# Transposing the normalised tiles of z1 and h2 by DMA instead of on TensorE, in an AdaLN transformer block

**Profiler page.** One profiled execution on the slowest core, in us unless ns is written; L12 is line 12 of the kernel. 1 busy time (PEld: TensorE's weight loads), 2 busy tenths in 40 slices (PEclk: granted clock), 3 DMA queues, 4 the chain that ended last, 5 costly groups with the idle time before them and its releaser, 6 DMA issues.

```text
span 2947.0 us, 39675 instructions
## 1 busy us (share of the span) xinstructions
PE 2820.9 (96%) x13268; PEld 1329.1 (45%) x13268; DVE 1625.4 (55%) x4330; ACT 867.8 (29%) x1590; POOL 546.7 (19%) x566
## 2 busy tenths in 40 slices
PE   6556999999999999999999999999999999999999
PEld 2323444444444444444444444444444444444444
DVE  5887546464654636465563746466464646546411
ACT  4434232222323232232323223232322323232221
POOL 1262212111121211112121211112121111212111
PEclk9778999999999999999999999999999999999999
DMA  7201010010101010010201001020100101010000
GB/s 252 95 22 50 1 41 31 14 57 7 65 0 57 15 37 34 11 61 0 72 0 39 32 11 61 0 72 0 39 32 14 57 4 68 0 39 33 15 33 15
DMA packets 51032, 109.74 MB, mean 37 GB/s; under 512 B 5649, under 2 KB 6929, under 8 KB 48353
## 3 DMA queue, kind: packets, MB, share of 16 engines
q1 hardware_dynamic: 50912, 108.58, 10.5%
HBM read 74.88 MB, written 33.69 MB: 37 GB/s over the span
## 4 chain that ended last, share of the span: by engine, by line
PE 92%; DVE 5%; issue 2%; ACT 0%; POOL 0%; DMA 0%; SPq 0%; POOLq 0%; DVEq 0%; ACTq 0%
PE gate_ps L427 8%; PE gate_ps L428 7%; PE gate_ps L429 7%; PE lin_ps L429 7%; PE lin_ps L427 7%; PE lin_ps L428 7%; PE acc L450 7%; PE acc L452 7%; PE acc L451 7%; PE bank L427 7%; PE bank L429 7%; PE bank L428 7%; PE bank L470 1%; PE bank L474 1%; DVE w L652 1%
## 5 line engine op out<-in xcount | busy, mean ns | idle before, releaser
L1188 POOL TENSOR_TENSOR hl<-hid,hl 128x512 f16<-128x512 f32 x256 | 317.3, 1240 | 1841.5 <-ACT hl L1041 1841.5
L900 DVE SCALAR_TENSOR_TENSOR hid<-lin_ps,u,hid 128x512 f32<-128x512 f32 x256 | 192.1, 751 | 571.2 <-PE lin_ps L429 567.3
L427 PE MATMUL gate_ps<-h2t,w 128*128 128x512 f16 x1024 | 389.0, 380 | 8.3 <-DVE h2t L895 8.3
L428 PE MATMUL gate_ps<-h2t,w 128*128 128x512 f16 x1024 | 389.1, 380 | 0.0
L429 PE MATMUL gate_ps<-h2t,w 128*128 128x512 f16 x1024 | 389.0, 380 | 0.0
L450 PE MATMUL acc<-w2t,hl 128*128 128x512 f16 x1024 | 388.1, 379 | 0.1
L427 PE MATMUL lin_ps<-h2t,w 128*128 128x512 f16 x1024 | 388.1, 379 | 0.0
L428 PE MATMUL lin_ps<-h2t,w 128*128 128x512 f16 x1024 | 388.1, 379 | 0.0
L429 PE MATMUL lin_ps<-h2t,w 128*128 128x512 f16 x1024 | 388.1, 379 | 0.0
L451 PE MATMUL acc<-w2t,hl 128*128 128x512 f16 x1024 | 388.1, 379 | 0.0
L452 PE MATMUL acc<-w2t,hl 128*128 128x512 f16 x1024 | 388.1, 379 | 0.0
(11 more groups left out here) (219 smaller groups left out, 3779.5 us busy)
## 6 DMA issues: line engine op xcount, KB each, us to landing
xa<-in_L_attn_X SPq DMA_DIRECT2D x16, 1024.0 KB, 5.3
x_rows<-xa SPq DMA_DIRECT2D x64, 256.0 KB, 2.2
xb<-x_rows SPq DMA_DIRECT2D x16, 1024.0 KB, 5.7
block_out<-xb SPq DMA_DIRECT2D x64, 256.0 KB, 2.1
w2t<-in_L_ffn_W SPq DMA_DIRECT2D x8, 1024.0 KB, 5.4
w<-in_L_wmod SPq DMA_DIRECT2D x6, 1024.0 KB, 13.5
ca<-mod_rows SPq DMA_DIRECT2D x16, 256.0 KB, 5.8
sa<-mod_rows SPq DMA_DIRECT2D x16, 256.0 KB, 5.9
```

The source lines that it names most:

```text
L427: pe.matmul(ps, lh, rh, start=k == 0, stop=False)
L428: pe.matmul(ps, lh, rl, start=False, stop=False)
L900: dve.scalar_tensor_tensor(hid[:], lin_ps[:], u3[:, j:j + 1], hid[:], ALU.mult, ALU.mult).then_inc(hid_done, 1)
L1188: pool.tensor_tensor(hl[:, j % 2, 1], hid[:], hl[:, j % 2, 0], ALU.subtract).then_inc(lo_done, 1)
```

**Old kernel.**

| | before |
|---|---|
| median of three runs | 2949.69 us |
| the profiled execution | 2948.78 us |
| its span | 2947.0 us |
| TensorE (PE) busy, matmuls | 2820.9 us (96%) x13268 |
| VectorE (DVE) busy | 1625.4 us (55%) x4330 |
| ScalarE (ACT) busy | 867.8 us (29%) x1590 |
| GpSimd (POOL) busy | 546.7 us (19%) x566 |
| share of PE in the chain that ended last | 92% (DVE 5%) |
| DMA | 109.74 MB, a mean of 37 GB/s |
| granted TensorE clock, mean | 0.981 |

**Computes.**

```python
x = X                                                    # [16, 512, 512]
sa, ca, ga, sb, cb, gb = split6(silu(c) @ wmod)          # one row of 512 of each per batch
ga, gb = sign_or_one(ga) * max(|ga|, 0.25), the same for gb
h = layernorm(x) * (1 + ca) + sa
# attention-like layer
Xn = layernorm(h) * gamma + beta                         # z1 is this layernorm, before gamma
Q, K, V = split3(Xn @ W_in + b_in)
K, V = rotary(K), rotary(V)
A = 0.5 * sum_over_rows(K/|K| * V/|V|) + 0.5             # 512 numbers per batch
x = x + ga * ((A * Q) @ W_out + b_out + h)
# hidden layers
h = layernorm(x) * (1 + cb) + sb                         # this is h2
hidden = fwht(silu(h @ W1.T) * (h @ W3.T)) / sqrt(H)
x = x + gb * (hidden @ W2.T)
```

**Change tried.** The normalised tiles stay where they lie, with rows on partitions. A tile in float32 is now in vt or kt (called flat), its high half is written by ScalarE and its low half by VectorE into hbuf (seen as nat, two tiles of two float16 halves), and one DMA issued by SyncE, of 128 by 1024 float16 elements, transposes both halves of the tile to z1t or to h2n. Scale and shift of h2 are rows there: they come as two more rows of mod_rows and are loaded over ca1 and sa, and VectorE applies them with the normalisation in two operations per tile. TensorE's z1T and h2T pieces are gone, with their uses of the PSUM banks, and so are the columns of scale and shift (cbs, cb_all) and their transposes. The statistics of the next x follow the copy to h2t in slot 15 instead of preceding the hidden step of that slot.

```diff
-BANK0 = ["z1T0", "z1T2", "K0", "K1", "K2", "K3", "A0", "Q1", "Q3", "O1", "O3", "h2T1", "h2T3"]
-BANK1 = ["z1T1", "z1T3", "V0", "V1", "V2", "V3", "Q0", "Q2", "O0", "O2", "h2T0", "h2T2"]
-
-PIECE_A = {4: ["V0"], 5: ["V1"], 6: ["V2"], 7: ["V3"], 8: ["Q0"], 9: ["Q1"], 10: ["Q3"], 11: ["O1"], 12: ["O3"],
-           13: ["h2T1"], 14: ["h2T3"]}
-PIECE_B = {2: ["z1T0", "z1T1"], 3: ["z1T2", "z1T3"], 4: ["K0"], 5: ["K1"], 6: ["K2"], 7: ["K3"], 8: ["A0"], 9: ["Q2"],
-           10: ["O0"], 11: ["O2"], 12: ["h2T0"], 13: ["h2T2"]}
+BANK0 = ["K0", "K1", "K2", "K3", "A0", "Q1", "Q3", "O1", "O3"]
+BANK1 = ["V0", "V1", "V2", "V3", "Q0", "Q2", "O0", "O2"]
+
+PIECE_A = {4: ["V0"], 5: ["V1"], 6: ["V2"], 7: ["V3"], 8: ["Q0"], 9: ["Q1"], 10: ["Q3"], 11: ["O1"], 12: ["O3"]}
+PIECE_B = {4: ["K0"], 5: ["K1"], 6: ["K2"], 7: ["K3"], 8: ["A0"], 9: ["Q2"], 10: ["O0"], 11: ["O2"]}
...
+        nat = hbuf[:].rearrange("p k d -> p (k d)").bitcast(F16).rearrange("p (k h d) -> p k h d", k=2, h=2)
+        flat = [vt[:], kt[:]]
...
+        def load_mods2(sp, b):
+            for k, dst in enumerate((ca1, sa)):
+                sp.dma_start(dst[:], mod_rows[b, 4 + k].unsqueeze(0).to_broadcast([P, D])).then_inc(mod2_in, 16)
...
-            for k, m in enumerate((1, 0, 2, 5)):
+            for k, m in enumerate((1, 0, 2, 5, 4, 3)):
                 sp.dma_start(mod_rows[:, k], mods[:, m]).then_inc(stored, 16)
-            sp.wait_ge(stored, 64)
...
+            def turn_z1(b, t):
+                sp.wait_ge(z1_lo, b * T + t + 1)
+                sp.dma_start_transpose(z1t[:, :, :, tile(t)].rearrange("p h c s -> p (h c) s"),
+                                       nat[:, t % 2].rearrange("p h d -> p (h d)")).then_inc(z1_in[t], 16)
...
+                if g >= 6:
+                    turn_z1(0, 2 * (g - 6))
+                    turn_z1(0, 2 * (g - 6) + 1)
...
                 if b < B:
+                    if b:
+                        for t in range(T):
+                            turn_z1(b, t)
+                    load_mods2(sp, b)
                     for t in range(T):
                         freed(sp, f"O{t}", b)
                         sp.dma_start(x1_rows[b, :, t], xa[:, t]).then_inc(spilled, 16)
+                    for t in range(T):
+                        sp.wait_ge(h2_lo, b * T + t + 1)
+                        sp.dma_start_transpose(h2n[:, :, :, tile(t)].rearrange("p h c s -> p (h c) s"),
+                                               nat[:, t % 2].rearrange("p h d -> p (h d)")).then_inc(h2_in[t], 16)
                     if b + 1 < B:
-                        sp.wait_ge(z2_ready, (b + 1) * T)
+                        sp.wait_ge(x1_read, (b + 1) * T)
                         sp.wait_ge(spilled, 16 * T * (b + 1))
                         load_x(b + 1)
...
-                elif name.startswith("z1T"):
-                    pe.wait_ge(z1_ready, b * T + t + 1)
-                    for c in range(C):
-                        ins = pe.transpose(ps[:, tile(c)], hbuf[:, t % 2, tile(c)], ident[:])
-                elif name.startswith("h2T"):
-                    pe.wait_ge(z2_ready, b * T + t + 1)
-                    for c in range(C):
-                        ins = pe.transpose(ps[:, tile(c)], hbuf[:, t % 2, tile(c)], ident[:])
                 elif name[0] in "KV":
-                    freed(pe, f"z1T{t}", b)
+                    pe.wait_ge(z1_in[t], 16 * (b + 1))
                     o = D if name[0] == "K" else 2 * D
                     ins = three(ps[:], [((z1t[:, 0, c, tile(t)], z1t[:, 1, c, tile(t)]),
                                          (win[:, 0, c, o:o + D], win[:, 1, c, o:o + D])) for c in range(C)])
                 elif name[0] == "Q":
-                    freed(pe, "z1T2", b)
-                    freed(pe, "z1T3", b)
+                    for turned in z1_in:
+                        pe.wait_ge(turned, 16 * (b + 1))
...
-            def z1_lo(b, t):
+            def z1_low(b, t):
                 dve.wait_ge(z1_hi, b * T + t + 1)
-                dve.tensor_tensor(z1t[:, 1, :, tile(t)], bank_of(f"z1T{t}")[:].rearrange("p (c k) -> p c k", k=P),
-                                  z1t[:, 0, :, tile(t)], ALU.subtract).then_inc(free_of(f"z1T{t}"), 1)
+                dve.tensor_tensor(nat[:, t % 2, 1], flat[t % 2], nat[:, t % 2, 0], ALU.subtract).then_inc(z1_lo, 1)
 
             def take(b, t, name, dst, bias):
 
...
                 if t:
                     dve.wait_ge(squares, 2 * (b * T + t))
                     dve.wait_ge(cross, b * T + t)
+                else:
+                    dve.wait_ge(z1_lo, (b + 1) * T)
...
                 layernorm_stats(b, [xa[:, k] for k in (t, t + 1)], t, mv_x1, r_x1)
-                link(b, dve.scalar_tensor_tensor(nb_x1[:, t:t + 2], mv_x1[:, t:t + 2, 0], -1.0, r_x1[:, t:t + 2], ALU.mult, ALU.mult))
-                dve.sem_inc(x1_ready, 1)
-
-            def h2_low(b, t, tmp):
+
+            def h2_affine(b, t):
+
+                if t == 0:
+                    dve.wait_ge(mod2_in, 32 * (b + 1))
+                if t < 2:
+                    dve.wait_ge(y_lo, (b + 1) * C)
+                else:
+                    dve.wait_ge(h2_lo, b * T + t - 1)
+                link(b, dve.scalar_tensor_tensor(flat[t % 2], xa[:, t], mv_x1[:, t, 0:1], ca1[:], ALU.subtract, ALU.mult))
+                dve.sem_inc(x1_read, 1)
+                dve.scalar_tensor_tensor(flat[t % 2], flat[t % 2], r_x1[:, t:t + 1], sa[:], ALU.mult, ALU.add).then_inc(h2_value, 1)
+
+            def h2_low(b, t):
                 dve.wait_ge(h2_hi, b * T + t + 1)
-                dve.tensor_tensor(h2n[:, 1, :, tile(t)], tmp[:].rearrange("p (c k) -> p c k", k=P), h2n[:, 0, :, tile(t)],
-                                  ALU.subtract).then_inc(h2_lo, 1)
+                dve.scalar_tensor_tensor(nat[:, t % 2, 1], flat[t % 2], col(S_H2), nat[:, t % 2, 0], ALU.mult, ALU.subtract)\
+                   .then_inc(h2_lo, 1)
 
             def attend_early(j, b):
 
                 if j == 0:
                     moments(b, T, 0, mv_x, r_x)
                     centre(b, 0)
-                if j == 3:
-                    z1_lo(b, 0)
-                if j == 15 and not (isinstance(b, int) and b == last):
-                    x_stats(b, b + 1)
 
             def attend(j, b, w2_steps=()):
 
...
                     modulate(b, 0)
                     centre(b, 2)
                 if j == 2:
+                    z1_low(b, 0)
+                    z1_low(b, 1)
                     modulate(b, 2)
                 if j == 3:
-                    z1_lo(b, 1)
                     residual_start(b, 0)
-                    z1_lo(b, 2)
-                    z1_lo(b, 3)
+                    z1_low(b, 2)
+                    z1_low(b, 3)
                 if 4 <= j < 4 + T:
                     take(b, j - 4, "V", vt, bias_v)
                     if j < 3 + T:
...
                     x1_stats(b, 0)
                     residual(b, 2)
                 if j == 12:
-                    dve.tensor_copy(cbs[:], cb_all[:, :, :, b]).then_inc(cb_ready, 1)
+                    h2_affine(b, 0)
+                    h2_affine(b, 1)
                     residual(b, 3)
+                    h2_low(b, 0)
+                    h2_low(b, 1)
                     x1_stats(b, 2)
                 if j == 13:
-                    h2_low(b, 0, vt)
-                    h2_low(b, 1, kt)
-                if j == 14:
-                    h2_low(b, 2, vt)
-                    h2_low(b, 3, kt)
+                    h2_affine(b, 2)
+                    h2_affine(b, 3)
+                    h2_low(b, 2)
+                    h2_low(b, 3)
                 if j == 15:
-                    dve.wait_ge(h2_lo, (b + 1) * T)
+                    for turned in h2_in:
+                        dve.wait_ge(turned, 16 * (b + 1))
                     dve.tensor_copy(h2t[:].rearrange("p h c s -> p (h c s)"), h2n.rearrange("p h c s -> p (h c s)")).then_inc(h2_ready, 1)
+                if j == 15 and not (isinstance(b, int) and b == last):
+                    x_stats(b, b + 1)
...
                 if t >= 2:
-                    full(act, f"z1T{t - 2}", b)
-                act.activation(hbuf[:, t % 2], h[:, t], ACT.Identity, scale=r_h[:, t:t + 1], bias=nb_h[:, t:t + 1]).then_inc(z1_ready, 1)
-
-            def z1_high(b, t):
-                full(act, f"z1T{t}", b)
-                act.activation(z1t[:, 0, :, tile(t)], bank_of(f"z1T{t}")[:].rearrange("p (c k) -> p c k", k=P), ACT.Copy)\
-                   .then_inc(z1_hi, 1)
+                    act.wait_ge(z1_lo, b * T + t - 1)
+                act.activation(flat[t % 2], h[:, t], ACT.Identity, scale=r_h[:, t:t + 1], bias=nb_h[:, t:t + 1]).then_inc(z1_ready, 1)
+                act.wait_ge(z1_ready, b * T + t + 1)
+                if t >= 2:
+                    act.wait_ge(z1_in[t - 2], 16 * (b + 1))
+                act.activation(nat[:, t % 2, 0], flat[t % 2], ACT.Copy).then_inc(z1_hi, 1)
...
-            def norm_x1(b, t):
-
```

(84 more changed lines are left out.)

**Predicted.** The prediction took TensorE, without idle time in the batches, to set the time. From 2949.7 us it took off 52 us for transposes and added 5 us for the first batch: about 2903 us, range 2886 to 3010 us.

**After the run.** The edit saved 1.8% of the run time.

The changed kernel takes 2895.09 us (median of four runs, 2894.02 to 2896.92) against 2949.74 us for the kernel before in the same comparison (2947.8 to 2950.51). The ratio is 0.9816, 95% interval [0.9805, 0.9828]: 54.7 us less.

A forecast was written before the change was run, and what follows sets the result against it.

The forecast's parts named there:

- What one group is worth, 0.43 us, and 52 us in all: TensorE's stream: each group of four transposes removed saves 0.43 us; 8 groups in 15 batches beside hidden layers save 52 us.
- The first stage 5 us slower: First batch, in the preparation where VectorE is busier: eight extra h2 operations of 0.75 us cost up to 6, put at 5.
- A DMA transpose may cost up to 5.3 us before anything waits: h2 path before the copy to h2t: some 21 us for four DMA transposes, 5.3 us each, about 11 for the last two.
- The strongest way to the other side: h2t 11 us late in each of 15 batches, 165 us lost against 52 saved, near 3065 us; slower overall had chance 0.29.
- VectorE's extra work, a few tenths per batch: VectorE, 55% busy in a 170 us batch: some 6 us more work may cost a few tenths of a microsecond per batch.

**Why the prediction was right.**

The main cause: TensorE is the engine that sets the time and has no idle time in the 15 batches beside the hidden layers, and eight groups of four transposes left its stream. With eight groups of four float32 transposes of the identity put back, whose results nobody reads, the changed kernel took 2948.5 us, the time of the kernel before (ratio 0.9996 [0.9987, 1.0006]); the change itself had brought 2949.74 to 2895.09 us. The time forecast was 2903 us, in a range of 2886 to 3010 us.

- **What one group is worth, 0.43 us, and 52 us in all.** Right. The copies to h2t come every 166.55 us after and 170.02 us before, 3.47 us or 8 x 0.434 us apart, 52.1 us in 15 batches. The step between two starts in the timeline gave this. The busy sum of the groups by line, 0.60 us per group, would have given 72 us: the durations of pipelined instructions overlap.
- **The first stage 5 us slower, from VectorE's extra work and two more stores.** Wrong in sign: the first copy to h2t starts at 259.3 us instead of 261.7, 2.4 us earlier. This is the step that failed, and most of the 8 us between 2903 and 2895. VectorE's extra work was there: it was busy for 203.8 of the first 260 us instead of 197.8, and on the first two tiles of h2 a lead of 4.7 us shrank to 0.5 us, 4.2 us against the 5 forecast. What the sum put at nothing are three gains and a price, read from the traces. First, V of batch 0 no longer waits until all four tiles of z1 have gone through TensorE and the two PSUM banks: from the first statistics of x to the first V tile it takes 43.2 us in the four traces with the change and 47.7 and 48.0 us in the two without, some 4.7 us less. Second, on the last two tiles of h2 2.6 us come back although VectorE has extra work there too: its halves no longer wait for ScalarE to take the tiles from the banks, for which VectorE had stood idle up to 2.1 us a tile. Third, the statistics of the next x and the wait for them no longer stand before the copy: 3.0 us. The price is that the last transpose takes 3.8 us to land. 4.7 - 4.2 + 2.6 + 3.0 - 3.8 is 2.3 us. Of these only the move of the statistics was run alone: in the kernel before it brought 2949.73 to 2946.8 us (ratio 0.999 [0.9981, 0.9999]).
- **A DMA transpose may cost up to 5.3 us before anything waits; nothing waits up to twice the plain 2.2 us.** Right where it was needed: it lands in 3.2 us, the last of four about 4.9 us before the copy. The room was judged well too: from the first issue to the copy it is 19.7 us and for the last two 9.5 us, against 21 and 11 forecast. The Trainium skill's page Advanced Engine Details and Errata, section X-Bar Transpose (TRN2), holds transposing DMAs to be as fast as regular ones, at an expected 350 to 400 GB/s. This trace does not agree for transposes of 256 KB between two places in SBUF: they land in 3.2 us, against 2.2 us for a plain store of the same size to DRAM, and they move 179 to 185 GB/s with the DMA engines 92 to 97% busy, where plain loads a few microseconds later move 403 GB/s. The measurement decides.
- **The strongest way to the other side, 3065 us with a transpose of 8 us.** It did not come, and it is real. With every h2 transpose done three times in a row the kernel took 3125.73 us (one run), 14.05 us more per batch. But the copy to h2t is only half of it: of TensorE's waits, 65.8 us were for the copy and 64.4 us for a silu held up behind ScalarE's wait for a free buffer, both from 400 to 2800 us, and after each gap TensorE ran at a granted clock of 0.50 for some 3 to 6 us.
- **VectorE's extra work, a few tenths per batch.** It cost nothing in the batches: VectorE is busy for 120 us more over the whole execution, and TensorE still waits for nothing from 400 to 2800 us.
- **Not in the prediction: without the move of the statistics two thirds of the gain would be lost.** The statistics of the next x were moved behind the copy to h2t. With them back ahead of the hidden step of slot 15, the changed kernel took 2931.79 us, 36.7 us more. The x load now waits in SyncE's order behind the h2 transposes (4.3 us in the batch looked at) and lands 5.8 us after its issue, too late for statistics in the old place; each batch took 168.51 us instead of 166.55, and the first copy came 8.1 us later. The forecast did not weigh this. That nothing was lost here is due to the change as it was written, not to the working of the forecast, and in that it was lucky.

**What to carry to other kernels.**

Where TensorE's stream has no gap, an operation taken off it is worth the step between two starts in the timeline, times its number. Putting a dummy of it back at the same rate tests this: here 53.4 us of 54.7 came back. When work moves to a DMA queue, follow also what stands behind it in the issuing engine's order: here the next x came later, and only because its reader was moved as well did 36.7 us of the gain stay. Look for in-order engines that wait for a buffer to be read, since their stalls hold up unrelated work.

**What the runs showed of the hardware.**

- In the changed kernel a DMA transpose of 128 x 1024 float16 within SBUF landed 3.2 us after its issue, a plain DMA of the same 256 KB to DRAM in 2.2 us. The issue of the transpose held SyncE's queue for 1.24 us, against 0.32 us for the plain one.
- With the h2 transposes done three times, TensorE stood idle for 4.1 to 5.9 us twice a batch. After one idle time of 4.6 us its granted clock was 0.50 for the next 5 us and matmuls started 0.43 us apart, so that the wait cost more than its length. With the statistics back in their old place, the first matmul after 1.78 us of idle time took 0.39 us, and the granted clock stayed at 1.00 from 400 to 2800 us.
